# A pad of 2368 or 26944 bytes between the positions of two DRAM buffers

### What is the reference?

```python
x = _conv(x, w_in, 0, 1)                       # 64 -> 192 channels, 1x1
xf = jnp.fft.rfft2(patches_16x16(x)) * fft_w   # a filter on each 16x16 patch
x = unpatch(jnp.fft.irfft2(xf))                # this is Y
x1 = _conv(x, w1, 0, c)                        # depthwise 1x1, 3x3, 5x5
x3 = _conv(x, w3, 1, c)
x5 = _conv(x, w5, 2, c)
g = jax.nn.gelu(x1, approximate=False)
out = _conv(jnp.concatenate([g * x3, g * x5, x1], axis=1), w_out, 0, 1)
```

### What does the change do?

The distance from one position's block to the next was 884,736 bytes for Y, which is 27 x 32768. It was 565,248 bytes for the gated rows, which is 17 x 32768 + 8192. Now it is 887,104 (27 x 32768 + 2368) and 592,192 (18 x 32768 + 2368). Since positions are no longer a whole number of rows apart, the zeroing of the frames of Y, which was 8 transfers over 64 partitions, becomes 32 transfers over 16.

```diff
 Y1G = 16 * Y1W
-Y1P = NG * Y1G
+Y1P = NG * Y1G + 1184
 Y1N = 16 * Y1P
 GDR = 2 * GW
+GDP = P * GDR + 13472
 XP = 64 * HW + 64
 XIM = P * XP
-GDN = KC * P * 32 * GW
+GDN = KC * 16 * GDP
...
-            rows = HID * 32 // 64
+            rows = HID * 2 // 4
             for par in range(RING):
                 for off, wide in ((0, 34), (1090, Y1W - 1090)):
-                    sp.dma_start(dram(a["Y1"], par * Y1N + off, [[Y1W * rows, 64], [Y1W, rows], [1, wide]]),
-                                 view(zero[:], 0, [[34, rows], [1, wide]], 64)).then_inc(zst, 16)
+                    for q in range(4):
+                        sp.dma_start(dram(a["Y1"], par * Y1N + q * rows * Y1W + off, [[Y1P, 16], [Y1W, rows], [1, wide]]),
+                                     view(zero[:], 0, [[34, rows], [1, wide]], 16)).then_inc(zst, 16)
...
-            sp.wait_ge(zst, 32 * RING)
+            sp.wait_ge(zst, 128 * RING)
...
                 G = S // 2
-                sp.dma_start(dram(a["Gd"], (n % RING) * GDN + G // 8 * 16 * P * GDR + (G % 8 * 16 + S % 2) * GDR,
-                                  [[P * GDR, 16], [2 * GDR, 8], [1, GDR]]),
+                sp.dma_start(dram(a["Gd"], (n % RING) * GDN + G // 8 * 16 * GDP + (G % 8 * 16 + S % 2) * GDR,
+                                  [[GDP, 16], [2 * GDR, 8], [1, GDR]]),
                              gs[S % 3][:]).then_inc(g_out[S % 3], 16)
...
-                sp.dma_start(gt[k][:], dram(a["Gd"], (n % RING) * GDN + (k * 16 + at) * P * GDR,
+                sp.dma_start(gt[k][:], dram(a["Gd"], (n % RING) * GDN + (k * 16 + at) * GDP,
                                             [[8 * GDR, 16], [GDR, 8], [1, GDR]])).then_inc(d_in[k], 16)
```

### Where does the old version spend its time?

One profiled execution on the slowest core, in us unless ns is written; L12 is line 12 of the kernel. 1 busy time (PEld: TensorE's weight loads), 2 busy tenths in 40 slices (PEclk: granted clock), 3 DMA queues, 4 the chain that ended last, 5 costly groups with the idle time before them and its releaser, 6 DMA issues.

```text
span 9736.0 us, 193235 instructions
## 1 busy us (share of the span) xinstructions
PE 8227.6 (85%) x68304; PEld 4601.3 (47%) x68304; DVE 5355.9 (55%) x7025; ACT 3775.6 (39%) x5412; POOL 3653.5 (38%) x2637
## 2 busy tenths in 40 slices
PE   1999999997488889898888888898988888898986
PEld 1444444443355545454555555454545545454543
DVE  2222222221367666676766666676766666666762
ACT  0110111101255545444554545454544545444541
POOL 2211222111144444444444444444444444444431
PEclk6999999998699999999999999999999999999998
DMA  9366545662156988988888888988888898988998
GB/s 104 57 104 103 90 86 86 100 103 52 35 139 172 250 240 247 247 245 244 243 250 241 246 239 247 245 253 244 240 244 238 248 247 248 239 257 240 246 279 310
DMA packets 1295113, 1934.16 MB, mean 199 GB/s; under 512 B 113088, under 2 KB 900672, under 8 KB 1277696
## 3 DMA queue, kind: packets, MB, share of 16 engines
q1 hardware_dynamic: 1294208, 1922.54, 77.1%
HBM read 1141.36 MB, written 780.93 MB: 197 GB/s over the span
## 4 chain that ended last, share of the span: by engine, by line
issue 39%; POOL 25%; PE 5%; DVE 2%; DMA 2%; ACT 1%; SPq 1%; POOLq 0%; DVEq 0%; ACTq 0%
POOL gs L865 15%; POOL y L860 7%; POOL xn L854 3%; PE dw L1176 2%; DMA yt<-Y 1%; PE front L1135 1%; DVE cw L999 1%; PE pd L1195 1%; PE front L1145 0%; PE pd L1191 0%; PE mid L1161 0%; DVE f L1028 0%; SPq L740 0%; DVE g L1050 0%; PE front L1125 0%
## 5 line engine op out<-in xcount | busy, mean ns | idle before, releaser
L1176 PE MATMUL dw<-ct,cw 128*128 128x363 f16 x18432 | 3295.2, 327 | 0.0
L865 POOL TENSOR_TENSOR gs<-g,gs 128x1104 f16<-128x1104 f32 x768 | 1834.7, 2389 | 2765.8 <-ACT gs L941 2765.8
L1176 PEld LDWEIGHTS dw<-ct,cw 128*128 128x128 f16 x18432 | 1704.6, 100 | 1387.0 <-issue 508.4
L567 PE MATMUL psC<-xn,c_Wc 128*128 (+1 forms) x9216 | 2043.3, 384 | 133.1 <-DVE img L506 89.5
L1050 DVE TENSOR_TENSOR g<-dw,g 128x363 f32<-128x363 f32 x2304 | 1202.4, 530 | 789.9 <-PE dw L1176 711.9
L935 ACT ACTIVATE g<-mid,c_w1g 128x363 f32<-128x363 f32 x2304 | 1177.6, 558 | 1150.5 <-PE mid L1161 1076.8
L567 PEld LDWEIGHTS psC<-xn,c_Wc 128*128 128x128 f16 x9216 | 902.7, 98 | 1262.2 <-issue 135.1
L860 POOL TENSOR_TENSOR y<-unfolded,y 128x512 f16<-128x512 f32 x768 | 1036.1, 1372 | 1183.2 <-ACT y L929 1183.2
L941 ACT ACTIVATE gs<-g 128x1104 f16<-128x1104 f32 x768 | 860.9, 1121 | 1401.3 <-DVE g L1050 1401.1
L999 DVE TENSOR_TENSOR cw<-c_tabs,c_cmask 128x1024 f16<-128x1024 f16 x768 | 1310.4, 1706 | 0.0
L506 DVE TENSOR_TENSOR img<-psC,img 128x512 f32<-128x512 f32 x256 | 176.8, 690 | 1580.7 <-PE psC L567 1304.0
(11 more groups left out here) (98 smaller groups left out, 5564.3 us busy)
## 6 DMA issues: line engine op xcount, KB each, us to landing
Gd<-gs SPq DMA_DIRECT2D x768, 552.0 KB, 5.5
gt<-Gd SPq DMA_DIRECT2D x768, 552.0 KB, 7.2
ct<-Y SPq DMA_DIRECT2D x384, 576.0 KB, 9.3
Y<-y SPq DMA_DIRECT2D x768, 264.0 KB, 7.1
yt<-Y SPq DMA_DIRECT2D x768, 264.0 KB, 8.3
img<-in_x SPq DMA_DIRECT2D x32, 2048.0 KB, 24.5
raw<-in_x SPq DMA_DIRECT2D x64, 1024.0 KB, 18.1
xs<-img SPq DMA_DIRECT2D x128, 512.0 KB, 9.8
```

The lines of the kernel that those rows point to most:

```text
L567: last = nc.tensor.matmul(psC[:, p, :], a["Wc"][:, wi, si * 4 + kw, :], view(xn[b][:], di * (RP + 2) * FR_W + (c * 4 + si) * FR_W + kw, [[ ...
L865: nc.gpsimd.tensor_tensor(gs[S % 3][:, 1], g[S % 2][:], gs[S % 3][:, 0], ALU.subtract).then_inc(glo, 1)
L1176: last = nc.tensor.matmul(dw[:, b, 0:NB], cw[S % 3][:, wi, q, :], view(ct[G % 3][:], s * Y1W + b * NB + (q // 2) * TP + q % 2, [[1, NB]]), ...
```

### How fast was the old version?

| | |
|---|---|
| time, median of 3 (lowest to highest) | 9727.63 us (9713.8 to 9742.14) |
| profiled execution | 9738.11 us, span 9736.0 us |
| TensorE matmul busy | 8227.6 us (85%) |
| VectorE busy | 5355.9 us (55%) |
| ScalarE busy | 3775.6 us (39%) |
| GpSimd busy | 3653.5 us (38%) |
| granted TensorE clock, mean | 0.925 of full speed |
| DMA | 1,295,113 packets, 1934.16 MB, 199 GB/s |
| share of the 16 DMA engines, the kernel's queue | 77.1% |

### What was predicted before the run?

TensorE was taken to set the steady-state pace, with the DMA engines nearly full beside it (share 0.88). A quarter of the 419.2 us yt wait was to go: 9728 - 108 = 9620 us, range 9440 to 9740.

### Did it help?

Run time stayed within half a per cent, up by 0.14%.

The kernel after takes 9744.02 us (median; 9727.61 to 9766.92) where the kernel before takes 9729.06 us (9707.17 to 9746.73): a ratio of 1.0014, 95% interval [1.0008, 1.0021]. The change cost about 15 us, a difference that is small but clear of the noise.

The account below looks back on a forecast made before the run.

Parts of the forecast that it names:

- The step that failed: Y's stores and ct loads: distance between positions costs them a fifth to a quarter; some 30 us DMA time per image go.
- the case that the prediction had named as 9728 us: Transfers striding over positions: the distance costs nothing, leaving the time at 9728 us; chance of same 0.28.
- part of the gap: Y's stores, about 176 GB/s against gt's 400: their short 528-byte packets keep that part of the gap; no size given.
- The second step: Projection's yt loads, queued behind: they land sooner, and a quarter of TensorE's 419.2 us wait goes, priced at 108 us.
- The sentence on the zeroing: Zeroing of Y's frames at the start: cut into 32 transfers, it is hidden under the weights' synthesis.
- The named way to a slower time: DMA queue order: quicker stores bunch operand loads, the yt wait grows by a tenth, 42 us, to 9770; slower 0.12.

### Why was the prediction wrong?

The forecast was 9620 us, 108 us quicker; the change made the kernel 15 us slower.

**The main cause of the measured outcome** is the recut zeroing of Y's frames, a by-product of the pad. Cut into 32 transfers over 16 partitions, it holds SyncE's queue for 88.6 us instead of 65.7, and the round trip of the synthesized weights through DRAM stands behind it in program order. TensorE's wait for the weights grew from 57.4 to 71.5 us, stage 1's first image load started at 161.3 instead of 144.8 us, and stage 2's first store of Y at 2576.6 instead of 2559.6 us. With the recut alone and no pad, the kernel took 1.0018 [1.0007, 1.0029] of the time before; with both pads and the zeroing left over 64 partitions it took 1.0004 [0.9995, 1.0013]. The loss is the zeroing's, and the pads are worth nothing measurable. Why the recut transfers leave the DMA engines half idle was not isolated.

**The step that failed** is the one that says a fifth to a quarter of the DMA time of Y's stores and of the loads of ct, the convolution's tiles of Y, came from the distance between positions. That was to save 30 us of DMA time per image, and the pads saved none: both of them with the zeroing as before left the time at 1.0004, which is the case that the prediction had named as 9728 us. The fifth to a quarter was read from the rates, 176 GB/s for the stores and 203 to 272 for ct against 400 for gt, the contiguous loads of gated rows. The stores' rate goes with their packets of 528 bytes. Two other kinds of transfer in the kernel before move rows of 512 bytes and have no positions to stride over. The first DMA view is of 145 to 185 us, where images are loaded from channels 65,536 bytes apart, and the second of 355 to 375 us, where the result of layer 0 is stored in blocks 33,024 bytes apart:

```profile
GB/s 0 75 284 176 177 175 175 176 176 175 176 175 176 192 185 176 176 175 176 176 176 175 175 176 177 195 180 174 177 174 174 179 176 176 176 178 176 198 178 176
```

```profile
GB/s 0 0 29 183 173 173 179 172 196 180 173 176 179 171 183 175 177 200 167 171 186 185 180 178 174 169 166 270 218 175 177 192 191 176 174 175 180 192 198 171
```

Both show about 176 GB/s, for a load and for a store, and both were there to read before the forecast. The prediction said that the short packets would keep "part of the gap"; they are all of it that these traces can find, though no run gave the stores longer packets. For ct, a run that read all tiles from one position's block, with no distance left, took 0.9996 [0.9983, 1.0009] of the time before: its lower rate isn't the distance's either, and what sets it was not isolated.

**A distance can make the stores slow, but 864 KiB does not.** With Y's positions exactly 4 MiB apart the stores fell to about 80 GB/s and the kernel took 1.1503 of the time before; with 4 MiB less 2368 bytes it took 1.0403. The Trainium skill ("DMA: Bandwidth & Descriptors", section "Latency and other measured facts") says that copies between DRAM tensors whose rows lie 4 MiB apart run at about half speed, while 512 KiB costs little. The stores agree, with 80 against 176 GB/s; the loads of ct, at 218 to 231 GB/s at the same 4 MiB, do not. The remainder over multiples of 32768 bytes, by which the change is described, decided nothing here: 27 x 32768 bytes exactly was as quick as 2368 more.

**The second step had the right direction and was too large.** It said that 30 us less DMA time per image would take a quarter off TensorE's 419.2 us wait for yt, the projection's loads of Y, and it put the gain at 108 us (the quarter is 105). Loading half of each ct tile took 33 us of DMA time per image away; the wait fell to 366.9 us, by an eighth, and the time by 75 us (0.992 [0.9906, 0.9935]). The 23 us that the wait for yt doesn't hold were not located. By this run, which takes bytes away and makes no transfer quicker, I estimate that the gain would have been some two thirds of the forecast, had the pads saved that DMA time.

**The sentence on the zeroing was wrong,** and it is the term that made the loss. It held the 32 transfers to be hidden under the synthesis of the weights, and so put them at nothing; they cost the 15 us. The timeline of before showed the opposite: the weights' store was issued at 81.0 us, right behind the last zeroing transfer, and TensorE then waited for what it brings. The named way to a slower time was that quicker stores bunch up the projection's loads and the wait for yt grows by 42 us. It did not happen either: the wait went from 419.2 to 424.7 us, and was 427.2 us with both pads and the zeroing over 64 partitions, where no time was lost.

### What carries over to other kernels?

Before a slow rate is put down to addresses, look for another transfer of the same packet size without the suspected stride, in the same trace; if it runs at the same rate, a pad has nothing to mend. A layout change also recuts the transfers that initialize the buffer: look at what stands behind them in the same queue, since a setup transfer that seems idle work may hold up the start. And in this kernel, with its queue 88% busy, added DMA time cost four fifths of its length or more while a seventh of the saved DMA time returned, so a gain should not be priced from a run that adds load.

### What was not expected of the hardware?

- Exactly 4 MiB between 16 positions halved the rate of stores (176 to about 80 GB/s) and left the loads of ct over the same distance at 218 to 231 GB/s.
- Saved and added DMA time weigh unequally here: by the queue's share, 111 us more per image cost 1459 us over 16 images (1780 us by the sum), while 33 us less per image gave 75 us (530 us by the sum).
- The same zeroing, bytes and packets alike, kept the DMA engines nine tenths busy over 64 partitions and four to five tenths over 16, and took 88.6 us instead of 65.7; partitions and number of transfers changed together.
